# Feed-forward frequency part of a fused conv and attention block: one image per step instead of one pair of images per two steps

### What does this kernel compute?

```python
def fmffn(x, fc1_w, fc1_b, cw, fc2_w, fc2_b):       # HID = 340, WS = 4
    t = jnp.transpose(x, (0, 2, 3, 1))
    t = jax.nn.gelu(jnp.einsum('bhwc,oc->bhwo', t, fc1_w) + fc1_b, approximate=False)
    t = t.reshape(b, nh, WS, nw, WS, HID).transpose(0, 1, 3, 2, 4, 5)
    f = jnp.fft.rfft2(t, axes=(3, 4), norm='ortho')
    f = f * jax.lax.complex(cw[..., 0], cw[..., 1])
    t = jnp.fft.irfft2(f, s=(WS, WS), axes=(3, 4), norm='ortho')
    t = t.transpose(0, 1, 3, 2, 4, 5).reshape(b, h, w, HID)
    t = jnp.einsum('bhwo,co->bhwc', t, fc2_w) + fc2_b
    return jnp.transpose(t, (0, 3, 1, 2))
y = silu(conv1x1(_gn(x), cv1_w))
a, bf = y[:, :128], y[:, 128:]
for i in range(3):
    bf = bf + attention(bf, qkv_w[i], proj_w[i], pe_w[i])
    bf = bf + fmffn(bf, fc1_w[i], fc1_b[i], cw[i], fc2_w[i], fc2_b[i])
return x + silu(conv1x1(jnp.concatenate([a, bf], axis=1), cv2_w))
```

### What was edited?

The fc2 products and the inverse are made for one image in every step instead of for two images in every odd one. The matmuls keep their weights but have 64 or 128 columns instead of 128 or 256, and there are twice as many. An image takes two bank fillings (24 matmuls each, in 6 and in 8 pieces) where a pair took four of 12. The two lists of job places become one for all steps. The inverse has 26 operations per image instead of 30 per pair. After the last attention step, the step that finishes it also has the fc2 of image 46 and the fc1 of image 47, ahead of the first part of the output stage.

```diff
-IDFT_OPS = 30
+IDFT_OPS = 26
...
-QK_AT = [(0, 0), (1, 1)]
-PROJ_AT = [(2, 2), (3, 0)]
-ROWS_AT, INV_AT = [(6, 1), (14, 1)], [(6, 3), (14, 3)]
-
-V_AT = [[(12, 2), (12, 2)], [(12, 2), (13, 2)]]
-V_T_AT = [[(13, 0), (13, 2)], [(15, 0), (15, 2)]]
-
-
-FC1_AT = [[(7, 1), (7, 2), (9, 0), (9, 2), (11, 3), (12, 0)],
-          [(7, 0), (7, 1), (10, 0), (10, 3), (11, 0), (11, 2)]]
-GELU_AT = [(12, 1), (12, 1)]
-
-FC2_AT = [[(3, 1), (3, 2), (3, 3)],
-          [(4, 0), (4, 3), (5, 0), (5, 1), (5, 3), (6, 0)],
-          [(7, 3), (8, 0), (8, 3), (9, 0), (9, 2), (9, 3)],
-          [(12, 2), (12, 2), (12, 2), (12, 3), (12, 3), (12, 3)]]
+QK_AT = [0, 5]
+PROJ_AT = [10, 12]
+ROWS_AT, INV_AT = [25, 57], [27, 59]
+V_AT, V_T_AT = [50, 52], [54, 61]
+FC1_AT = [20, 22, 40, 42, 44, 46]
+GELU_AT = 49
+
+FC2_AT = [[13, 14, 15, 16, 17, 18],
+          [29, 30, 31, 33, 34, 35, 37, 38]]
...
-    if post if s else ffn:
-        for n, at in enumerate(FC1_AT[s]):
+        if ffn:
+            for piece, at in enumerate(FC2_AT[n]):
+                add("fc2", n, at, piece)
+    if post:
+        for n, at in enumerate(FC1_AT):
             add("fc1", n, at)
-    if ffn and s == 1:
-        for n, pieces in enumerate(FC2_AT):
-            for piece, at in enumerate(pieces):
-                add("fc2", n, at, piece)
...
-    z = sb(st, "z", [P, HT, Z_SLOTS, 2, WIN])
+    z = sb(st, "z", [P, HT, Z_SLOTS, WIN])
...
-        step(2 * q, q, 0, True, True, True, True)
-        step(2 * q + 1, q, 1, True, True, False, True)
-
-        step(2 * PAIRS, PAIRS, 0, False, True, False, False)
+        step(IMAGES - 2, 0, True, True, True, True)
+        step(IMAGES - 1, 1, True, True, False, True)
+
+        step(IMAGES, 0, False, True, False, True)
         if leave:
             leave(0, 0)
-        step(2 * PAIRS, PAIRS, 0, False, False, False, True)
-        if leave:
             with eng.Fori(1, LEAVE_EARLY) as r:
                 leave(r, 1)
-        step(2 * PAIRS + 1, PAIRS, 1, False, False, False, True)
+        step(IMAGES + 1, 1, False, False, False, True)
...
-            def transform(q, s):
-
-
-                img = 2 * q - 2 + s
-                if s == 0:
-
-                    pool.wait_ge(idft_step, IDFT_OPS * (q - 1) + 1)
+            def transform(img):
+
+                pool.wait_ge(idft_step, IDFT_OPS * img + 1)
...
-                n, taken = 2 * WIN, [0]
+                n, taken = WIN, [0]
...
-            with pool.Fori(2, PAIRS + 1) as q:
-                for s in range(2):
-                    transform(q, s)
-                inverse(q)
+            with pool.Fori(1, IMAGES) as i:
+                transform(i)
+                inverse(i)
...
                 elif kind == "fc2":
                     if n == 0 and piece == 0:
-                        pe.wait_ge(fc2_w_in, 32 * ((2 * q - 2) // N_IMG) + 32)
-                        pe.wait_ge(dft_step, DFT_IMG * (2 * q + 1))
-                    cols = 2 * WIN
-
-                    if n == 0:
-                        products = [(cols * w, w, w, 1, t, t == 0, t == HT - 1)
-                                    for w in range(4) for t in range(HT)]
-                    else:
-                        products = [(2 * cols * (e % 2), *part, 2, t, (t, x) == (0, 0), (t, x) == (HT - 1, 1))
-                                    for e in (2 * n - 2, 2 * n - 1) for t in range(HT)
-                                    for x, part in enumerate(((4 + e, 4 + 3 * e), (A_COEF + e, 5 + 3 * e)))]
+                        pe.wait_ge(fc2_w_in, 32 * ((j - 2) // N_IMG) + 32)
+                        pe.wait_ge(dft_step, DFT_IMG * j)
+
+
+                    products = [(WIN * w, w, w, 1, t, t == 0, t == HT - 1)
+                                for w in range(4) for t in range(HT)] if n == 0 else []
+                    products += [(WIN * (4 + 2 * e) - HALF * n, *part, 2, t, (t, x) == (0, 0), (t, x) == (HT - 1, 1))
+                                 for e in ((0, 1), (2, 3, 4, 5))[n] for t in range(HT)
+                                 for x, part in enumerate(((4 + e, 4 + 3 * e), (A_COEF + e, 5 + 3 * e)))]
```

More of the change, by code:

```diff
@@ L701, with bank_jobs @@
 SPLIT_AT, INVERT_AT = 23, 25
-QK_AT = [(0, 0), (1, 1)]
-PROJ_AT = [(2, 2), (3, 0)]
-ROWS_AT, INV_AT = [(6, 1), (14, 1)], [(6, 3), (14, 3)]
-V_AT = [[(12, 2), (12, 2)], [(12, 2), (13, 2)]]
-V_T_AT = [[(13, 0), (13, 2)], [(15, 0), (15, 2)]]
-FC1_AT = [[(7, 1), (7, 2), (9, 0), (9, 2), (11, 3), (12, 0)],
-          [(7, 0), (7, 1), (10, 0), (10, 3), (11, 0), (11, 2)]]
-GELU_AT = [(12, 1), (12, 1)]
-FC2_AT = [[(3, 1), (3, 2), (3, 3)],
[3 rows of a table removed]
-def bank_jobs(s, attn, post, prep, ffn):
-    jobs = {(c, h): [] for c in range(CHUNKS) for h in range(HEADS)}
+QK_AT = [0, 5]
[6 more added lines that the diff above has]
+          [29, 30, 31, 33, 34, 35, 37, 38]]
+def bank_jobs(attn, post, prep, ffn):
+    jobs = [[] for _ in range(CHUNKS * HEADS)]
     def add(kind, n, at, piece=0):
@@ L730, in bank_jobs @@
             add("qk", n, QK_AT[n])
-            add("v", n, V_AT[s][n])
-            add("vt", n, V_T_AT[s][n])
+            add("v", n, V_AT[n])
+            add("vt", n, V_T_AT[n])
         if post:
@@ L810, in layers @@
     used = {k: sem(st, f"{k}_used") for k in ("qk", "v", "vt", "rows", "inv", "proj", "fc1", "fc2")}
-    per = {"qk": 2, "v": 2, "vt": 2, "rows": 2, "inv": 2, "proj": 2, "fc1": 2 * HT, "fc2": 4}
+    per = {"qk": 2, "v": 2, "vt": 2, "rows": 2, "inv": 2, "proj": 2, "fc1": 2 * HT, "fc2": 2}
     split_step = sem(st, "split_step")
@@ L843, in layers, with count, image_at @@
     pe_col = lambda dy, dx: 3 * (dy + 1) + dx + 1
[L845 to L854, removed]
+    behind = {"proj": 1, "fc1": 1, "fc2": 2}
+    def count(kind, n, j):
         if kind in ("rows", "inv"):
             return 2 * j + 1 + n
-        return per[kind] * (j - 1 if kind == "proj" else j + 1) + n
+        return per[kind] * (j - behind[kind] if kind in behind else j + 1) + n
+    def image_at(i, at):
+        return state[:, i % N_IMG, at] if isinstance(i, int) else \
+            state[:, bass.ds(i % N_IMG, 1), at].rearrange("p o n -> p (o n)")
     def run(eng, step, leave=None):
-        step(-1, -1, 1, False, False, True, False)
-        step(0, 0, 0, True, False, True, False)
-        step(1, 0, 1, True, True, True, False)
+        step(-1, 1, False, False, True, False)
+        step(0, 0, True, False, True, False)
+        step(1, 1, True, True, True, False)
         with eng.Fori(1, PAIRS - 1) as q:
-            step(2 * q, q, 0, True, True, True, True)
-            step(2 * q + 1, q, 1, True, True, True, True)
-        q = PAIRS - 1
-        step(2 * q, q, 0, True, True, True, True)
-        step(2 * q + 1, q, 1, True, True, False, True)
-        step(2 * PAIRS, PAIRS, 0, False, True, False, False)
+            step(2 * q, 0, True, True, True, True)
+            step(2 * q + 1, 1, True, True, True, True)
+        step(IMAGES - 2, 0, True, True, True, True)
+        step(IMAGES - 1, 1, True, True, False, True)
+        step(IMAGES, 0, False, True, False, True)
         if leave:
             leave(0, 0)
-        step(2 * PAIRS, PAIRS, 0, False, False, False, True)
-        if leave:
             with eng.Fori(1, LEAVE_EARLY) as r:
                 leave(r, 1)
-        step(2 * PAIRS + 1, PAIRS, 1, False, False, False, True)
+        step(IMAGES + 1, 1, False, False, False, True)
         if leave:
@@ L935, in fc2_weights @@
                 def fc2_weights():
-                    wait_from(sp, used["fc2"], 4 * (first // 2))
+                    wait_from(sp, used["fc2"], 2 * first)
                     sp.dma_start(b_fc2[:], io["L1_conv_fc2_b"][layer].rearrange("(p o) -> p o", o=1)).then_inc(fc2_w_in, 16)
@@ L1043, in transform @@
                     op(su_x, xs[:, :, 0:16], xs[:, :, 16:32], add, True)
-                    zt = z[rows, t, :, s, :].rearrange("p w (h n) -> p w h n", n=8)
+                    zt = z[rows, t].rearrange("p w (h n) -> p w h n", n=8)
                     xq = hid[rows, t, 0:HALF].rearrange("p (f h y n) -> p f h y n", f=2, h=8, y=4)
@@ L1061, in transform, with inverse @@
                     op(zt[:, 12:22:3], zt[:, 10:20:3], minus.broadcast_to([ROWS[t], 4, 8, 8]), ALU.mult, True)
-            def inverse(q):
-                done = [IDFT_OPS * (q - 1) + 1]
+            def inverse(img):
+                done = [IDFT_OPS * img + 1]
                 def op(out, a, b, f, settled=False):
@@ L1071, in op @@
                     done[0] = done[0] + 1
-                pool.wait_ge(used["fc2"], 4 * q)
-                pool.wait_ge(dft_step, DFT_IMG * (2 * q + 1))
-                n, taken = 2 * WIN, [0]
-                space = z[:].rearrange("p t w s n -> p (t w s n)")
+                pool.wait_ge(used["fc2"], 2 * img + 2)
+                pool.wait_ge(dft_step, DFT_IMG * (img + 2))
+                n, taken = WIN, [0]
+                space = z[:].rearrange("p t w n -> p (t w n)")
                 def new(slots):
@@ L1083, in new @@
```

(96 more changed lines are left out.)

### Where does the old version spend its time?

One profiled execution on the slowest core, in us unless ns is written; L12 is line 12 of the kernel. 1 busy time (PEld: TensorE's weight loads), 2 busy tenths in 40 slices (PEclk: granted clock), 3 DMA queues, 4 the chain that ended last, 5 costly groups with the idle time before them and its releaser, 6 DMA issues.

```text
span 5026.6 us, 70360 instructions
## 1 busy us (share of the span) xinstructions
PE 4178.9 (83%) x17522; PEld 1490.7 (30%) x17522; DVE 3832.9 (76%) x4911; ACT 3731.6 (74%) x6655; POOL 2365.2 (47%) x3621
## 2 busy tenths in 40 slices
PE   4798687888888888888888888888888888888887
PEld 1233222332232233223223323322332332233234
DVE  7894487778878887887877788778887878888732
ACT  1221388888888888888888888888888888888842
POOL 6300005436544743644564374456437436544754
PEclk9898798999999999999999999999998999999988
DMA  5324222212112121221212121121311212121135
GB/s 204 142 108 188 69 47 54 44 24 45 26 35 36 26 45 25 47 52 31 41 26 43 26 42 29 26 46 24 72 26 34 38 26 44 25 43 29 26 138 201
DMA packets 128910, 283.48 MB, mean 56 GB/s; under 512 B 31088, under 2 KB 37744, under 8 KB 121712
## 3 DMA queue, kind: packets, MB, share of 16 engines
q1 hardware_dynamic: 128624, 280.95, 23.3%
HBM read 189.76 MB, written 91.10 MB: 56 GB/s over the span
## 4 chain that ended last, share of the span: by engine, by line
PE 30%; issue 19%; DVE 14%; ACT 9%; POOL 9%; DMA 5%; SPq 2%; DVEq 1%; ACTq 0%; POOLq 0%
PE bank L1440 8%; PE pv_ps L1472 7%; PE max_ps L1487 5%; DVE neg_max L1242 5%; PE s_ps L1458 4%; ACT max_ps L1175 4%; DMA k_st<-parts_scratch 4%; ACT prob L1165 3%; PE bank L1422 3%; POOL z L1070 3%; POOL z L1018 2%; POOL tmp L1018 2%; DMA parts_scratch<-parts 1%; DVE att L1280 1%; POOL hid L1018 1%
## 5 line engine op out<-in xcount | busy, mean ns | idle before, releaser
L1242 DVE TENSOR_REDUCE neg_max<-max_ps 128x1 f32<-128x1024 f32 x1536 | 1865.7, 1218 | 573.5 <-PE max_ps L1487 523.5
L1165 ACT ACTIVATE prob<-s_ps 128x512 f32<-128x512 f32 x3072 | 1756.0, 612 | 598.8 <-PE s_ps L1458 586.4
L1175 ACT ACTIVATE max_ps<-max_ps,neg_max 128x1024 f32<-128x1024 f32 x1536 | 1698.0, 1105 | 81.2 <-DVE neg_max L1242 79.3
L1487 PE MATMUL max_ps<-k_st,q_st 96*128 96x512 bf16 x3072 | 968.4, 398 | 432.1 <-ACT max_ps L1175 318.7
L1458 PE MATMUL s_ps<-q_st,k_st 99*128 99x512 bf16 x3072 | 1185.0, 396 | 79.2 <-ACT prob L1165 58.9
L1472 PE MATMUL pv_ps<-prob,v_t 128*32 128x512 f32 x6144 | 876.3, 644 | 1.0 <-ACT prob L1165 1.0
L1070 POOL TENSOR_TENSOR z<-tmp 128x256 f32<-128x256 f32 x144 | 101.0, 727 | 1483.2 <-DVE tmp L1331 1481.3
L1458 PEld LDWEIGHTS s_ps<-q_st,k_st 99*128 99x128 bf16 x3072 | 303.1, 99 | 1116.7 <-ACT prob L1165 822.0
L1018 POOL TENSOR_TENSOR tmp<-hid 128x512 f32<-128x512 f32 (+1 forms) x288 | 325.5, 1182 | 654.2 <-ACT hid L1152 639.8
L1280 DVE SCALAR_TENSOR_TENSOR att<-v,w_pe,att 128x496 f32<-128x496 f32 (+3 forms) x768 | 589.5, 768 | 0.1
L1440 PE MATMUL bank<-z,w_fc 128*128 128x256 f32 (+3 forms) x2304 | 516.4, 359 | 46.8 <-DVE v L1308 24.8
(11 more groups left out here) (125 smaller groups left out, 3855.2 us busy)
## 6 DMA issues: line engine op xcount, KB each, us to landing
parts_scratch<-parts SPq DMA_DIRECT2D x48, 768.0 KB, 3.6
q_st<-parts_scratch SPq DMA_DIRECT2D x288, 128.0 KB, 6.2
k_st<-parts_scratch SPq DMA_DIRECT2D x288, 128.0 KB, 6.6
xa<-in_x SPq DMA_DIRECT2D x32, 1024.0 KB, 7.7
norm<-inv_scratch SPq DMA_DIRECT2D x384, 64.0 KB, 2.0
x_scratch<-xa SPq DMA_DIRECT2D x16, 1024.0 KB, 4.1
x<-x_scratch SPq DMA_DIRECT2D x12, 1024.0 KB, 5.5
fc_freq_scratch<-fc_f SPq DMA_DIRECT2D x3, 3072.0 KB, 9.8
```

The source lines that it names most:

```text
L1165: nc.scalar.activation(prob[c % 2][:, h, :], s_ps[i % 2][:], ACT.Exp).then_inc(prob_ready, 1)
L1175: nc.scalar.activation(max_ps[unit % 2][:], max_ps[unit % 2][:], ACT.Exp, bias=neg_max[:, odd, unit:unit + 1], accum_out=row_sum[:, odd, u ...
L1242: nc.vector.tensor_reduce(neg_max[:, odd, unit:unit + 1], max_ps[unit % 2][:], op=ALU.max, axis=AX.X, negate=True).then_inc(max_ready, 1)
L1487: last = nc.tensor.matmul(max_ps[unit % 2][:, keys], q_st[at][0:KQ, h, first:first + P], k_st[at][0:KQ, h, keys], start=True, stop=True)
```

### How fast was the old version?

| | |
|---|---|
| median of three runs | 5027.02 us (5019.7 to 5034.32) |
| profiled execution, span | 5026.6 us, granted TensorE clock 0.944 |
| TensorE matmul busy | 4178.9 us (83%), 17522 instructions |
| TensorE weight load busy | 1490.7 us (30%) |
| VectorE busy | 3832.9 us (76%) |
| ScalarE busy | 3731.6 us (74%) |
| GpSimd busy | 2365.2 us (47%) |
| fc2 matmuls (L1440) | 2304 instructions, 516.4 us, of them 1/4 with 128 columns and 3/4 with 256 |
| first and last fc2 matmul start | 883.3 and 4955.0 us |

### Faster or slower?

Change in run time: +1.2%.

| | before | after |
|---|---|---|
| median | 5030.67 us (4 runs) | 5095.43 us (4 runs) |
| ratio | | 1.0123, 95% interval 1.0104 to 1.0143 |
| profiled span | 5026.6 us | 5097.6 us |
| mean granted TensorE clock | 0.944 | 0.927 |

The forecast was 5005 us with a range of 4950 to 5085 us; the time lies above it, on the other side of the kernel before.

The account below looks back on a forecast made before the run. No engine was taken as full in attention: ScalarE, VectorE and TensorE pass tiles around in every slot. From 5027 us, 15 us lost in the steps and 37 us saved in the tail gave 5005 us, range 4950 to 5085.

Parts of the forecast that it names:

- the burst of 24 large instructions goes away: Late in the odd attention step: removing this TensorE burst was counted as a gain, with pieces of at most 1.05 us.
- the small difference between odd and even steps: Attention loop before: odd step 88.1 us, even 86.5; the odd step's 19.6 us of products cost it only 1.6 us.
- 12.6 us into each of them: Every attention step: 12.6 us of products cost 1.1 us over the even step, 87.6 against mean 87.3; 15 us lost.
- The price of the smaller matmuls: TensorE's fc2 products: 25.2 us for two images against 19.6 per pair, 2.8 us more per image, 134 us if unhidden.
- GpSimd stays in time: Attention steps: GpSimd's transform ends 5.3 us before the second product piece; an image's inverse fits before the next transform.
- The tail: Behind the last attention: a transform of about 35 us and roughly half an inverse drop out, less about 15; 37 us saved.
- The way to the other side: Attention steps pay product pieces in full at dense places, 1.7 us or more each: 5072 us; slower by over 0.3%: 0.30.

### Why was the prediction wrong?

**The main cause, with no term in the sum: TensorE fetches its loop again in every iteration.** The change adds 192 TensorE instructions to a loop of 1636. With them the loop reaches into an eighth block of 16 KB of instruction memory, and from then on it is fetched again at its 21 jumps back: 19 waits of the scores in which TensorE waits for nothing that the profile shows, 59.5 us in all, and 214 instruction transfers against 23. The same loop body placed in 7 blocks took 5055.75 us and in 8 blocks 5098.47 us, so this is 43 of the 65 us that were lost. (That comparison has an uncertainty of about 15 us.) The prediction's sum took a step to be made of engine work alone and had no term for this. The kernel before, untouched in its loop but moved into an eighth block by 140 instructions run once ahead of it, became 0.43% (22 us) slower with 212 transfers. The Trainium skill ("Runtime: NRT & Kernel Launch", Instruction fetch mechanics) gives TensorE 128 KiB, 2048 instructions, refilled in blocks of 256, and says that a taken branch whose target is not in the current window of two pages forces a fetch. On the size of a transfer and the stall the traces agree. On the window they do not: with the loop in 7 blocks the jump back went six blocks back without a fetch (25 transfers in the whole run). And 1730 instructions, fewer than 2048, were already refetched when they lay in 8 blocks. Nine transfers came with each iteration, (214 - 25) / 21: the eight blocks and, as I read it, one fetched ahead, which takes the place of the first. No run tests that reading further.

**The cost of a step: "the burst of 24 large instructions goes away" was counted in favour of the change, but that burst ran in ScalarE's shadow.** It ran while ScalarE computed the gelu, when no exponential could be delayed; in the other slots of a step, each of one score matmul and one exponential, extra TensorE work can delay the next exponential. I read the small difference between odd and even steps (1.6 us for 19.6 us of products) as the general price of product time in the busy slots, and put 12.6 us into each of them for 1.1 us, or 0.3 us more than the mean step before. Measured, the mean step of the loop grew by 1.8 us (88.44 to 90.27 us), and by 1.2 us (to 89.66) in the profiled run of the kernel without the fetches, which was 13 us above that kernel's median. The 1.6 us themselves came from one pair: over the whole loop even and odd steps took the same time before, 88.40 and 88.49 us. After the change no products stand at the gelu, and TensorE waited there for ScalarE, in the step looked at 5.25 us, and then ran at the lower clock; these waits of the scores are 253 us in all against 59, and with those of the row maxima TensorE waited 471 us for ScalarE against 378. With the loop in 7 blocks, so without the fetches, the kernel was still about 20 us slower than before. The same kernel with its second bank of products back in the slots of the gelu, its first one at slots 32 to 37 and the v products moved took 4949.96 us, some 100 us less with the same instructions. So products in all steps need not cost time; the places decided it. Which of the moves did how much was not tested. Nor is it shown how the 20 us divide between the lost shadow and the longer TensorE time of the smaller matmuls (642.0 us of fc2 matmuls in the changed kernel, 516.4 us before); the fast kernel has 596.6 us of them, so that time alone does not make a kernel slow.

**The price of the smaller matmuls was too high.** The sum had 12.6 us per image for 96 instructions, against 9.8 us before (half of 19.6). Back to back at the end of the run, 48 instructions with 64 columns take 5.52 us and 48 with 128 columns 5.62 us, 11.1 us together: 1.3 us more per image, not 2.8. In the sum this is little: scaled as there (1.6 us for 19.6 us of products), 1.5 us too much per step is about 6 us of the whole, an estimate.

**GpSimd stays in time: right.** TensorE waited for a transform once in the whole run, 12.8 us, in the tail. (The margin given, 5.3 us, was that to the second product piece; to the first, at 1766.76 us, it was 3.7 us.) The inverse of one image starts at 4882.7 and ends at 4900.1 there, ahead of the next transform. How thin the margin can get showed when the first products were moved to slot 28 and the second to 50: 35 waits for GpSimd, 116 us, and 5239 us.

**The tail gained 10 us, not 37.** The forecast had one transform and half an inverse drop out of what follows the attention. The inverse is shorter, but the last transform, that of image 47, begins only 1 us earlier when counted from the last attention's proj: 57.4 us behind it before (first row), 56.4 us after (second row).

```profile
4891.47 2.10 POOL L1018 TENSOR_TENSOR tmp<-hid 128x512 f32<-128x512 f32 x2 [4.85 <-ACT hid L1152]
```

```profile
4971.83 2.10 POOL L1001 TENSOR_TENSOR tmp<-hid 128x512 f32<-128x512 f32 x2 [0.27 <-POOL state L1053]
```

This transform needs the fc1 of image 47, which now stands behind the products of image 46, and GpSimd does the inverse of image 46 first. GpSimd's last state update ends 138.7 us behind the proj instead of 154.1, 15 us earlier. And TensorE's program is in order, and the first part of the output stage stands behind the same products and fc1: it starts 50.8 us after the last attention's proj (4966.3 - 4915.5) instead of 4.7 us. From there TensorE is busy to the end of its work at 5090 us but for one gap of 1 us. The forecast had 52 us saved here, less 15 us for the later output stage; in the end it was 10 us. In all, the sum missed 43 us for the fetch, 27 us in the tail, and some 20 us more in the steps: the 90 us between 5005 and 5095.

**The way to the other side was named with 5072 us.** It had the direction and the place, dense product slots paid in full in each step, but not the fetch that made up two thirds of the loss. That its 1.7 us per step is close to the measured 1.8 is luck: 0.6 us (90.27 - 89.66) to 0.9 us (43 / 48) of the 1.8 is the fetch.

### What carries over to other kernels?

Look at what an unrolled loop adds to the instruction count of its fullest engine, and at the instruction queues of the page: a jump back that begins to fetch costs microseconds each time, and where the loop starts can matter as well as its length. When work is spread evenly over steps, find out first in whose shadow the old burst ran; put work of the in-order engine where the others are busy with something long. Then check who produces its operands: moving the first six pieces by up to four slots made some 280 us of difference here.

### What did the runs show of the hardware?

- Instructions that run once, long before a loop, changed the time of the loop by 22 us in one kernel and 43 us in the other, only by where they put it. Whether and why the same 21 stalls cost the two kernels differently was not tested.
- A float32 matmul instruction with 64 columns comes as often as one with 128: 0.115 and 0.117 us (5.52 / 48, 5.62 / 48), while 256 columns take 0.229. So below 128 columns something other than the columns sets the pace; the time of a weight load fits. The Trainium skill ("TensorE: Matmul & The Clock Gate", LDWEIGHTS) has the load time as columns / 1.2 in ns, 107 ns for 128; the measured spacing is 8 to 10% above it. Tiles of 84 rows take as long as those of 128 (1.00 us for eight with 64 columns), and it says too that the number of rows does not matter.
- Short stalls of TensorE are paid more than once. With 116 us of waits for GpSimd in 35 stalls the kernel took 289 us more (5239.16 - 4949.96) than with 28 us of them in 3 stalls, at a mean granted clock of 0.913 against 0.955. In the profiled runs, 262 us apart, 209 us of the difference are matmul busy time (4380.8 against 4171.4 us for the same 19826 instructions).
